# A linear-attention block whose tiles compute their scores as two 64x64 diagonal blocks, with the rest from a compact state

## What was changed

A tile is cut into two sub-tiles of 64 tokens. Scores are computed only for the two diagonal blocks of 64 keys by 64 queries, one in the upper and one in the lower 64 partitions of the bank, so that scores, the copy for GpSimd, the masks and the masked scores have half the elements, and each of the masks and the copy is one operation per tile where there were four. What lies between the sub-tiles comes from the state: two states are kept, one for each sub-tile, and both advance by 64 tokens at a time. The state holds 32 columns for each group of two heads in place of 128 columns with zeroes outside the heads; keys by values is computed for such groups alone. The state product, the numerators and keys by values become more and smaller matmuls. GpSimd masks by a multiplication, where it used a select.

The slots are laid out anew on every engine. The output product of the feed-forward part moves one slot later: slot T takes it for tile T-3 and at its start; the scores stand together, as do the two hidden halves; numerators go to banks 0 and 1 and keys by values to banks 2 and 3, which the scores use too, and the output product takes bank 6.

The diff, cut to its core. In the loops of VectorE and TensorE (after each line of "..." that a slots loop follows, and in the last `one_batch`) only the new text is shown, since the old one stands in the kernel above.

```diff
+        num_out = ps[:, 0:2, 0:KH * SUB]
+        kv_out = ps[:, 2:4, 0:KH * 2 * HD]
...
-        q_par = sb("q_par", [P, KH, TB, 2, P])
+        q_par = sb("q_par", [P, KH, TB, 2, 2, SUB])
         k_sum = sb("k_sum", [P, BPB, KH, BLK])
-        raw = sb("raw", [P, 2, 2 * KH, P])
+        raw = sb("raw", [P, 2, 2 * KH, SUB])
...
-        probs = sb("probs", [P, PAIRS, KH, 2, P])
-        state = sb("state", [P, KH, P])
-        state_add = sb("state_add", [P, KH, P])
+        probs = sb("probs", [P, PAIRS, KH, 2, SUB])
+        state = sb("state", [P, 2, KH, 2 * HD])
+        state_add = sb("state_add", [P, 2, KH, 2 * HD])
...
-        def wo_bank(n):
-            return bank_g1 if n < TILES - 1 else bank_x[1]
-
-        def y_bank(n):
-            return bank_x[0] if n < TILES - 2 else bank_x[1] if n < TILES - 1 else bank_g0
+        def y_out(n):
+            bank = bank_g0 if n < TILES - 2 else bank_x[n - (TILES - 2)]
+            return bank[:, 0:D]
...
-                T0 = batch * TPB
-                B0 = batch * BPB
-                for t, up, down in slots(batch, first, last):
-
-
-                    reached(pool, num_done, T0 + t)
-                    for h in range(KH):
-                        for i, j in enumerate(POOL_PAIRS):
-                            reached(pool, raw_copied, halves_done(T0 + t, h, len(POOL_PAIRS), i))
-                            pl.affine_select(out=probs[:, j, h], in_=raw[:, i, 2 * h:2 * h + 2],
-                                             compare_op=ALU.is_ge, fill=0.0, base=0, pattern=[[0, 2], [1, P]],
-                                             channel_multiplier=-1).then_inc(pool_masked, 1)
-                    if T0 + t:
-                        inv_std("ln3", T0 + t)
+                for t, T in slots(batch):
+                    after_front = T > 0 and has_front((T - 1) % TPB, last and t > 0)
                     if not last:
                         inv_std("ln1", t + 1)
-                    if down:
-                        ffn_inv_std(T0 + t - 2)
-                    ending = last and t == TPB - 1
-                    if down and not ending:
-                        inv_std("fin", T0 + (t - 1))
-                    inv_std("ln2", T0 + (t + 1))
-                    if 0 < t < TPB - 1:
-
-                        reached(pool, kv_read, batch * (TPB - 1) + (t + 1))
-                        pl.tensor_tensor(state[:], state[:], state_add[:], ALU.add).then_inc(state_ready, 1)
-                    if down and not ending:
-                        add_residual(T0 + t - 2)
+                    if after_front:
+                        inv_std("ln3", T)
+                    reached(pool, num_done, T)
+                    reached(pool, raw_copied, T + 1)
+                    if T == 0:
+                        pool.wait_ge(causal_sub_ready, 1)
+                    pl.tensor_tensor(probs[:, 0:2].rearrange("p j h e t -> p (j h e) t"),
+                                     raw[:].rearrange("p j g t -> p (j g) t"),
+                                     causal_sub[:].unsqueeze(1).to_broadcast([P, 4 * KH, SUB]),
+                                     ALU.mult).then_inc(pool_masked, 1)
+                    if T and not after_front:
+                        inv_std("ln3", T)
+                    if T >= 3:
+                        inv_std("fin", T - 2)
+                        add_residual(T - 3)
+                    if T >= 2:
+                        ffn_inv_std(T - 2)
+                    if t < TPB - 1:
+                        reached(pool, kv_read, T + 2)
+                        pl.tensor_tensor(state[:, 0], state[:, 1], state_add[:, 1], ALU.add).then_inc(state_mid, 1)
+                        reached(pool, state_mid, batch * (TPB - 1) + t + 1)
+                        pl.tensor_tensor(state[:, 1], state[:, 0], state_add[:, 0], ALU.add).then_inc(state_ready, 1)
+                    inv_std("ln2", T + 1)
...
-            def raw_half(h, n):
-
-
-                for i, j in enumerate(POOL_PAIRS):
-                    reached(act, scores_done, halves_done(n, h, PAIRS, i))
-                    if n:
-                        reached(act, pool_masked, halves_done(n - 1, h, len(POOL_PAIRS), i))
-                    copy(raw[:, i, 2 * h:2 * h + 2].rearrange("p e t -> p (e t)"),
-                         bank_s[j][:, 2 * h * P:2 * (h + 1) * P]).then_inc(raw_copied, 1)
+            def raw_out(T):
+                reached(act, scores_done, 2 * T + 1)
+                reached(act, pool_masked, T)
+                copy(raw[:].rearrange("p j g t -> p j (g t)"), ps[:, 0:2, 0:D]).then_inc(raw_copied, 1)
...
-            def mask_half(h, n):
-
-                for i, j in enumerate(DVE_PAIRS):
-                    reached(dve, scores_done, halves_done(n, h, PAIRS, len(POOL_PAIRS) + i))
-                    ve_.tensor_tensor(probs[:, j, h],
-                                      bank_s[j][:, 2 * h * P:2 * (h + 1) * P].rearrange("p (e t) -> p e t", t=P),
-                                      causal[:].unsqueeze(1).to_broadcast([P, 2, P]),
-                                      ALU.mult).then_inc(dve_masked, 1)
+            def mask(T):
+                reached(dve, scores_done, 2 * T + 2)
+                if T == 0:
+                    dve.wait_ge(causal_sub_ready, 1)
+                ve_.tensor_tensor(probs[:, 2:4].rearrange("p j h e t -> p j (h e) t"),
+                                  ps[:, 2:4, 0:D].rearrange("p j (g t) -> p j g t", t=SUB),
+                                  causal_sub[:].unsqueeze(1).unsqueeze(1).to_broadcast([P, 2, 2 * KH, SUB]),
+                                  ALU.mult).then_inc(dve_masked, 1)
+            def read_kv(dst, out, count):
+                reached(dve, kv_done, count)
+                if count == 1:
+                    dve.wait_ge(pair_block_ready, 1)
+                wide = pair_block[:].unsqueeze(1)
+                if len(dst.shape) == 4:
+                    ve_.tensor_tensor(dst, out, wide.unsqueeze(1).to_broadcast([P, 2, KH, 2 * HD]), ALU.mult).then_inc(kv_read, 1)
+                else:
+                    ve_.tensor_tensor(dst, out, wide.to_broadcast([P, KH, 2 * HD]), ALU.mult).then_inc(kv_read, 1)
...
+            def write_x1(T):
+                reached(dve, ln_rstd["ln2"], T + 1)
+                reached(dve, out_ready, T - 3)
+                ve_.scalar_tensor_tensor(x1[:, T % 4], bank_g1[:, 0:D], rstd["ln2"][:], x_all[:, T],
+                                         ALU.mult, ALU.add).then_inc(x1_ready, 1)
+                reached(dve, x1_ready, T + 1)
+                moments("ln3", x1[:, T % 4], T + 1)
...
+                for t, T in slots(batch):
+                    g, b, r = block_tile(T)
                     front, early = has_front(t, last), first and t < TB
+                    nblk, nb = g + 1, (g + 1) % BPB
+                    after_front = T > 0 and has_front((T - 1) % TPB, last and t > 0)
+                    if T and not after_front:
+                        mask(T)
+                    if T:
+                        write_x1(T - 1)
+                    if early and r == 2:
+                        capped_k(nblk, nb)
+                    elif front and r == 2:
+                        add_k(nblk, nb)
+                    elif front and r == 3:
+                        sum_k(1, nblk, nb)
+                    if T >= 3:
+                        scale_y(T - 3)
+                    if after_front:
+                        mask(T)
+                    if T >= 2:
+                        hid_mean(T - 2)
                         for half in range(2):
+                            centre_half(half, T - 2)
+                    if T >= 3:
+                        normalise_y(T - 3)
...
+                    if T:
+                        split_x1T(T - 1)
+                    if front and r == 2:
+                        sum_k(0, nblk, nb)
+                    reached(dve, num_done, T + 1)
+                    reached(dve, den_rows_ready, T + 1)
+                    ve_.tensor_tensor(oT[:].rearrange("p a (s t) -> p s a t", s=2),
+                                      num_out.rearrange("p s (a t) -> p s a t", a=KH),
+                                      den_rows[:].rearrange("p a (s t) -> p s a t", s=2), ALU.mult).then_inc(oT_ready, 1)
+                    if T < TILES - 1:
+                        if t < TPB - 1:
+                            read_kv(state_add[:], kv_out.rearrange("p s (a c) -> p s a c", a=KH), T + 2)
+                        else:
+                            read_kv(state[:, 1], kv_out[:, 0].rearrange("p (a c) -> p a c", a=KH), T + 2)
                     if first and t == 0:
                         above_cut(0, 0, fc_nat, fc_flat)
                     if first and t == 1:
                         above_cut(1, 0, proj_nat, proj_flat)
+                    if T >= 2:
+                        for half in range(2):
+                            split_uT(half, T - 2)
...
+            def hidden_half(half, n):
```

(219 more changed lines are left out.)

280 lines of the change are left out of this document (73 added, 207 removed).

## The program it belongs to

```python
def attention(x, Wq, Wk, Wv, Wo):              # 16 heads of 16 channels
    q = elu((x @ Wq.T).reshape(B, L, 16, 16)) + 1.0
    k = elu((x @ Wk.T).reshape(B, L, 16, 16)) + 1.0
    v = (x @ Wv.T).reshape(B, L, 16, 16)
    kv_cumsum = cumsum(einsum('blhd,blhe->blhde', k, v), axis=1)
    k_cumsum = cumsum(k, axis=1)
    out = einsum('blhd,blhde->blhe', q, kv_cumsum)
    denom = clip(einsum('blhd,blhd->blh', q, k_cumsum), 1e-06, None)
    return (out / denom[..., None]).reshape(B, L, 256) @ Wo.T

def ffn(x, W_fc, ln_w, ln_b, W_proj):          # ternary weights, 1024 hidden
    h = gelu(x @ absmean(W_fc).T)
    return layernorm(h, ln_w, ln_b) @ absmean(W_proj).T

x = x + _layernorm(attention(_layernorm(x), ...))
x = x + _layernorm(ffn(_layernorm(x), ...))    # x: (16, 1024, 256) float32
```

## Where the time went without the edit

| | before |
|---|---|
| median of 3 runs | 267.74 us (267.37 to 267.93) |
| the profiled execution: its time, the span of its slowest core | 266.93 us, 265.4 us |
| spans of the 8 cores | 260.5 to 265.4 us |
| TensorE (PE) matmul busy in the span | 230.1 us, 87% |
| TensorE weight loads (PEld) | 180.9 us, 68% |
| VectorE (DVE) | 196.8 us, 74% |
| ScalarE (ACT) | 152.6 us, 58% |
| GpSimd (POOL) | 125.6 us, 47% |

### Profiler output for the unedited kernel

One profiled execution on the slowest core, in us unless ns is written; L12 is line 12 of the kernel. 1 busy time (PEld: TensorE's weight loads), 2 busy tenths in 40 slices (PEclk: granted clock), 3 DMA queues, 4 the chain that ended last, 5 costly groups with the idle time before them and its releaser, 6 DMA issues.

```text
span 265.4 us, 6521 instructions; the slowest of 8 cores (260.5 to 265.4 us)
## 1 busy us (share of the span) xinstructions
PE 230.1 (87%) x1862; PEld 180.9 (68%) x1862; DVE 196.8 (74%) x462; ACT 152.6 (58%) x341; POOL 125.6 (47%) x243
## 2 busy tenths in 40 slices
PE   0797987899998989999989989999989889898780
PEld 0585864766877778687768686778676848677670
DVE  6759568565978875679898864679797786967684
ACT  2457542357558574696366657885584544645470
POOL 5122115054656545537494624355666382745224
PEclk9999557699999999999999999999999999999997
DMA  5993000000000000000000000000000000000001
GB/s 138 302 301 132 2 0 1 2 0 1 2 20 4 21 2 0 23 0 22 2 20 2 21 2 21 2 21 2 14 9 21 2 21 2 21 2 21 4 0 59
DMA packets 7186, 8.28 MB, mean 31 GB/s; under 512 B 624, under 2 KB 6768, under 8 KB 7152
## 3 DMA queue, kind: packets, MB, share of 16 engines
q1 hardware_dynamic: 6864, 7.61, 9.3%
q10 hardware_dynamic: 288, 0.26, 0.3%
HBM read 5.77 MB, written 2.10 MB: 30 GB/s over the span
## 4 chain that ended last, share of the span: by engine, by line
PE 54%; DVE 18%; issue 12%; POOL 6%; ACT 5%; DVEq 2%; ACTq 1%; POOLq 0%
PE ps L1211 9%; PE ps L1074 7%; PE ps L1172 6%; PE ps L1366 5%; PE ps L1263 5%; PE ps L1388 4%; DVE hid_u L822 3%; PE ps L1112 3%; PE ps L1201 3%; PE ps L1084 3%; PE ps L1355 2%; PE ps L1400 1%; ACT uT L391 1%; DVE y L850 1%; DVE x L1006 1%
## 5 line engine op out<-in xcount | busy, mean ns | idle before, releaser
L349 POOL TENSOR_SCALAR_AFFINE_SELECT probs<-raw 128x256 f32<-128x256 f32 x64 | 33.6, 552 | 29.1 <-ACT raw L391 28.5
L482 ACT ACTIVATE hid_u<-ps,x_rstd 128x512 f32<-128x512 f32 x30 | 20.6, 689 | 27.4 <-PE ps L1172 27.1
L326 POOL TENSOR_TENSOR ffn_rstd<-ffn_ve,minus_half 128x1 f32<-128x1 f32 x16 | 14.0, 874 | 38.4 <-DVE ffn_ve L835 38.4
L806 DVE TENSOR_TENSOR probs<-ps,causal 128x256 f32<-128x256 f32 x64 | 24.1, 414 | 10.6 <-PE ps L1263 10.3
L1263 PE MATMUL ps<-q_par,kT 32*128 32x256 f32 x256 | 30.0, 430 | 1.3 <-ACT raw L391 1.1
L1211 PE MATMUL ps<-w_projT,uT 128*128 128x256 f32 x208 | 27.7, 285 | 1.5 <-DVE uT L829 1.5
L1211 PEld LDWEIGHTS ps<-w_projT,uT 128*128 128x128 f32 x208 | 25.1, 188 | 4.3 <-issue 4.3
L308 POOL TENSOR_TENSOR ln_ve<-ln_mv,eps_col 128x1 f32<-128x1 f32 x40 | 14.2, 355 | 25.6 <-DVE ln_mv L687 24.2
L822 DVE SCALAR_TENSOR_TENSOR hid_u<-hid_u,hid_neg_mean,ln_w_rows 128x512 f32<-128x512 f32 x30 | 25.1, 876 | 1.5
L1263 PEld LDWEIGHTS ps<-q_par,kT 32*128 32x128 f32 x256 | 15.9, 186 | 14.0 <-issue 13.4
L1201 PE MATMUL ps<-ident,hid_u 128*128 128x128 f32 x120 | 18.1, 277 | 7.5 <-DVE hid_u L822 6.9
(11 more groups left out here) (161 smaller groups left out, 530.7 us busy)
## 6 DMA issues: line engine op xcount, KB each, us to landing
out<-out_sb SPq DMA_DIRECT2D x16, 128.0 KB, 1.7
x_all<-x SPq DMA_DIRECT2D x3, 512.0 KB, 9.7
hid_u<-w_fc_t SPq DMA_DIRECT2D x1, 1024.0 KB, 10.7
v_pad<-w_proj_t SPq DMA_DIRECT2D x1, 1024.0 KB, 13.0
k_tok<-w_kqv_t SPq DMA_DIRECT2D x3, 256.0 KB, 6.0
ln_w_rows<-ln_w SPq DMA_DIRECT2D x1, 512.0 KB, 8.7
x_all<-x ACTq DMA_DIRECT2D x2, 128.0 KB, 2.8
x_all<-x SPq DMA_DIRECT2D x2, 128.0 KB, 2.6
```

Of the source, the lines that this page charges most:

```text
L349: pl.affine_select(out=probs[:, j, h], in_=raw[:, i, 2 * h:2 * h + 2], compare_op=ALU.is_ge, fill=0.0, base=0, pattern=[[0, 2], [1, P]], c ...
L482: sc.activation(hid_of(n)[:, half * HALF_F:(half + 1) * HALF_F], ffn_bank(n)[half], ACT.Gelu, scale=x1_rstd[:, n % 4:n % 4 + 1], accum_out ...
L806: ve_.tensor_tensor(probs[:, j, h], bank_s[j][:, 2 * h * P:2 * (h + 1) * P].rearrange("p (e t) -> p e t", t=P), causal[:].unsqueeze(1).to_ ...
```

## Expected

TensorE was taken to bound the kernel, waiting for VectorE only in the last stretch. Small records +18 us, idle regained -14, tail +1 make +5 on 267.7: 272.7, put at 272 us, range 258 to 284.

## Measured

New time over old: 0.9614, so faster.

| | before | after |
|---|---|---|
| median | 267.56 us (267.24 to 267.93, 4 runs) | 257.39 us (256.93 to 257.55 and one of 268.82, 4 runs) |
| ratio after to before, 95% interval | | 0.9614 (0.9591 to 0.9636) |
| span of the slowest core | 265.4 us | 255.3 us |
| TensorE busy, instructions | 230.1 us, 1862 | 214.1 us, 3478 |
| TensorE not busy (span less busy) | 35.3 us | 41.2 us |

The kernel is 10.2 us faster. I had forecast 272 us, and so a slower kernel. The run of 268.82 us fell in a slower state of the chip, with one die's cores at a granted clock of 0.80 to 0.85, and the ratio leaves it out (without it the median is 257.23 us). TensorE issues nearly twice the instructions in 16.0 us less busy time, and its idle time has grown, not shrunk.

A forecast was written before the change was run, and what follows sets the result against it.

The forecast's parts named there:

- the pace of small records: TensorE's attention products: narrow matmul records at 26 to 34 ns each, 1.3 to 2 us more per tile without overlap.
- the term of +18 us: TensorE's attention products: about 1.1 us more per tile with row halves overlapping in part, 18 us over 16 tiles.
- the idle time regained: TensorE's waits: shorter masks and the output product moved one slot later return 14 us, of 17 us at most.
- The tail: End of the kernel: 1 us lost because the tail grows longer.
- The output product one slot later: Last slots: the move takes the output product's chain out of their loop; counted within the 14 us regained.
- The strongest way to the other side: Small records on different row and column groups overlap fully, freed engines return about 10 us: 258 us; chance of faster 0.42.

## Review

### Why the prediction was wrong

**The main cause.** The kernel became 10.2 us faster because there is less work inside a tile, above all for TensorE. Its four attention products (scores, numerators, state product, keys by values) take 45.8 us of busy time where they took 67.5, though in 2496 records where there had been 880; the scores alone went from 30.0 to 12.9 us. TensorE's other work took 5.7 us more, so its busy time fell from 230.1 to 214.1 us. With the old wide scores computed on top in the new kernel, TensorE was busy 17.6 us more, and the time rose by 13.0 us to 270.36, over the kernel before. In the old order, with scores, copies, masks and numerators at half width and the other half left out, the slowest core's time fell by 5.4 us at a lower clock (0.925) and the median core's span by 7.3 us, where the changed kernel has 8.4; between two cores at clocks of 0.975 and 0.982 it was 8.0 us, for 11.7 us less of TensorE's time. So about 0.7 us of time go with each us of TensorE's, and 16.0 us would make 11 or 12 (an estimate from these two runs, the second of which also had its masks halved); 10.2 were measured. The gain hangs on the shorter masks as well: with TensorE's work left as short as it is and only the copy and both masks done twice, the time rose by 12.7 us.

**The wrong step: the pace of small records.** The prediction put them at 26 to 34 ns, and so at 1.1 to 2 us more per tile, 18 us in all. It took this from sixteen records of the denominators that load 128 weight columns for 8 moving columns and take 106 ns each, and divided by four. In the trace after they take 15 ns (numerators), 17 (keys by values), 18 (state) and 19 ns (scores). In busy time the numerators fell from 19.0 to 14.3 us (10 to 18 us more had been forecast), the state product and keys by values stayed within 1.1 us (9.5 to 10.6, 9.0 to 8.0; some 9 us more each had been forecast), and the scores saved 17.1 us (5 had been forecast). The last of these was mis-sized from its other end too: the prediction priced the old scores at 80 ns a record, from the faster of a tile's two runs of them, where all 256 took 30.0 us, 117 ns each. So the term of +18 us was 21.7 us less.

That the load of 32 weight columns doesn't cost 26 ns a record is shown in the old order as well: the numerators with their 32 weight columns unchanged and 64 moving columns in place of 128 went from 32 to 34 ns a record to 18 ns. At these widths the pace follows the stream. Below them it no longer does: in the kernel after, records with 32 weight columns take about 17 ns for 32 moving columns and 15 to 18 for 64. What stops it there, the load, the issue or something else, is open. Where the load is of 128 columns, as for the old scores, half the moving columns (256 to 128) brought them from 30.0 to 24.0 us only, a fifth for half the stream. A likely reason for the difference is that records of 32 columns find room side by side in the array, where records of 128 columns don't.

The Trainium skill ("TensorE: Matmul & The Clock Gate", "LDWEIGHTS (loading the stationary operand)") gives a load as columns divided by 1.2, in ns; by that 32 columns would be 27 ns, an estimate. Taken as a spacing of records it doesn't hold here, where they stand 15 to 18 ns apart with their loads. The Trainium skill ("TensorEngine Tiling (Array Packing)", "Key Properties") says that different tiles can load weights and multiply in parallel; for tiles of different columns the traces agree: in the old order records of all 128 rows, on four column groups in turn, stand 18 ns apart, less than the 27 ns of that estimate for one load.

**What doesn't explain the pace.** Neighbouring records lie in different row halves of the array, which I took for the likely reason. With all of one half first the numerators went from 14.3 to 16.4 us and the time from 257.4 to 260.4, not to 267 or more. So this is a small part of it, 15.3 ns a record against 14.7.

**The second wrong step: the idle time regained.** The prediction gave 14 of TensorE's idle us back, through shorter masks and the output product moved one slot later. TensorE's idle time went from 35.3 to 41.2 us. Its products now end sooner than what they wait for, above all the attention output that VectorE scales (10.5 us in 10 waits, where it had been 1.3 us in one). But the shorter masks are no free gift either: the gain needs them. In the new order the numerators waited 0.5 us for GpSimd's mask; with that mask done twice (1.3 us more per tile) they waited 12.5 us and the time went up by 9.6 us, to 267.03. With the copy and VectorE's mask twice as well it was 12.7 us. The new order does all scores first and has one mask of 1.29 us per tile behind one copy of 0.60 us; the numerators need the whole of it. So TensorE's work and the masks both stand on the path, one behind the other: giving both back cost 25.2 us, the sum of 13.0 and 12.7 within half a us. These are prices of added work, and not shares of the 10.2 us: GpSimd's mask twice is more than the four masks of before (42 us for 33.6), and part of it may reach the time through VectorE, whose centring of the hidden layer took 748 ns on average in the changed kernel and 922 ns with GpSimd's mask doubled.

**The right steps.** The tail was forecast 1 us longer, and is 0.4 us longer. The output product one slot later was to take its chain out of the loop of the last slots: a turn takes 9.7 us where it took 11.2 to 11.7, some 5 us over three turns. That was counted among the 14 us. The strongest way to the other side was put at 258 us, with small records that cost nothing more and 10 us given back by the freed engines. The time came within 0.6 us of it, but by another sum, so that closeness is luck: the four products cost 21.7 us less, TensorE's other work 5.7 more, and its idle time grew by 5.9.

**What stays open.** The new order was not tried without the new products, and the new products not in the old order. The old order with the work inside the tile halved brought 7.3 of the 8.4 us by the median core's span, so the order isn't needed for most of the gain; but that run left out what the states make up for. In the new order the same wide score records took 24.5 us of TensorE's time where they had taken 30.0, so the order may carry part of the saving. With the loads about as before (TensorE 5.6 and GpSimd 12.8 us more) the new order took 282.6 us, 15.1 more than the old one, and how much of that is the order's own is not separated.

### What to carry to other kernels

Don't price small matmul records on separate column groups by the pace of full-width weight loads: take it from a group in the trace that uses the same part of the array. Here that was the numerators' own 32 ns for 128 moving columns, which came to 18 ns for 64. And don't scale it down for ever: with 32 or 64 moving columns the groups took 15 to 18 ns a record. Take a group's cost before the change from its whole busy time, not from its best run in the chain (117 ns a record here, and not 80). Don't count the savings of the engines that feed TensorE as filling its idle time; follow the one operation that the next product needs (scores, copy, mask, numerators), as it can have no slack even on an engine that is half idle. Doubling an operation into a buffer that nobody reads is a cheap test of whether it stands on the path, though it prices the added work and not the saving. And before a run's busy time is compared with another's, look at the clocks of the cores that they come from.

### What the runs showed of the hardware

TensorE's granted clock, 1.00 in every stretch from 66 to 242 us of the kernel before, falls to its lower level (1.2 GHz) several times in the kernel after. Columns are us, busy time of PE, PEld, DVE, ACT and POOL, granted clock, DMA share and GB/s:

```profile
119.00:120.00 1.00, 0.89 (x7) 0.44 (x5) 0.86 (x4) 1.00 (x5) 0.38 (x1) 1.00 0.07 16
120.00:121.00 1.00, 0.00 (x0) 0.00 (x0) 1.00 (x2) 1.00 (x3) 0.34 (x1) 1.00 0.00 0
121.00:122.00 1.00, 0.12 (x1) 0.15 (x2) 1.00 (x4) 0.03 (x1) 0.00 (x0) 1.00 0.38 131
122.00:123.00 1.00, 1.00 (x4) 0.78 (x5) 1.00 (x2) 0.00 (x0) 0.00 (x0) 0.76 0.00 0
123.00:124.00 1.00, 1.00 (x6) 0.89 (x5) 1.00 (x4) 0.00 (x0) 0.34 (x1) 0.50 0.00 0
```

Here TensorE had stood still for 2 us, waiting for `oT`, and the clock fell right behind it. The mean from 66 to 230 us is 0.96, which is at most 0.04 x 164 = 6.6 us of full-speed work (an estimate). What it costs one group is seen in the output product of the feed-forward part, first at a granted clock of 1.00, then of 0.50:

```profile
98.58 1.89 PE ps L1218 x16
...
177.64 3.24 PE ps L1218 x16
```

A kernel that shortens TensorE's work but leaves it such waits can give part of the gain back in this way; that the waits cause the falls is likely from their place, and was not tested.

VectorE's centring of the hidden layer (128 x 512) takes 740 to 753 ns in the kernel after, where none of the 30 overlaps a mask of GpSimd. In the kernel before 27 of the 30 overlapped one, and the mean was 876 ns; with GpSimd's mask doubled in the new kernel the 9 that overlapped took up to 1704 ns. So an operation on one of these two engines can lengthen one on the other; which others it touches was not looked into.

Doing half the elements in one operation in place of four brought ScalarE's copy to 45%, VectorE's mask to 46% and GpSimd's, with a multiplication in place of a select, to 61% of its former time.
